# An eight-core kernel of four image layers: the attention's addition and the last norm's small operations move within VectorE's steps of the MLP pipeline

## Chip, cores and metric

The kernel runs on one Trainium2 chip with all eight cores. Each core runs the same program on its own data, and no core waits for another. The metric is the device time of one execution in microseconds (us), which is that of the slowest core. Inside a core, five engines work side by side and wait for each other through semaphores: TensorE (PE in the profile; PEld is its weight load), VectorE (DVE), ScalarE (ACT), GpSimd (POOL) and SyncE (SP), which issues the DMAs.

## What is computed

The input is 2 x 32 images of 128 x 128 pixels. Four layers follow, each of the form `x = x + layer(group_norm(x))`. Layers 0 and 1 are attention blocks with Fourier convolutions, layer 2 resamples with a filter, and layer 3 is a convolution over the full spectrum. The end of layers 0 and 1, cut from the reference:

```
attention = inorm(projd + xa, norm_g[1], norm_b[1])
an = inorm(attention, norm_g[2], norm_b[2])
m = fno_layer(an, wM0, ..., norm 3, act=True)      # spectral convolution + skip term, gelu
m = fno_layer(m, wM1, ..., norm 4, act=False)
output = inorm(m, norm_g[5], norm_b[5]) + attention
x = x + output
```

`inorm` normalizes each image by its own mean and variance. So the new x is the old x, plus the attention, plus the last norm of the second MLP convolution.

## The kernel before

A core holds the 32 images of its batch element in SBUF with one image row per partition: an image is a block of 128 columns. Four images are a *unit* of 512 columns, and there are NU = 8 units. The program is written out by hand for each engine, as one list of instructions, and the engines meet by counting semaphores; the order of the code is the order of work on each engine.

The end of a layer, from the attention's projection to the new x, is a software pipeline of 28 steps (`for i in range(STEPS)`, on all engines). The two convolutions of the MLP are NM = 16 items: item m below 8 is unit m of the first, from 8 on unit m - 8 of the second. In step i TensorE transforms item i - 3 (L1131) and item i - 4 (L1117), GpSimd and VectorE multiply item i - 4 by the weights (L1459, L1460 on VectorE, then two small operations on GpSimd), TensorE transforms item i - 5 back (L1155), ScalarE copies it (L826), VectorE takes statistics of item i - 6 on the spectrum (L1433), and TensorE makes the image of item i - 9 (L1144), which ScalarE normalizes (L850). Item i - 10 then gets its skip term on VectorE: four operations L1501 in the first convolution, followed by the gelu on ScalarE (L856), or one operation over 512 columns (L1581) and four statistics for the last norm (L411) in the second.

Each norm is worked out for two units at a time, with a round trip over the engines. In every odd step from 7 to 21, VectorE sums up the spectrum's statistics (L1439 to L1449), TensorE forms moments of them (`first_moments`, L1078 and L1080), VectorE reads these in the next step (L1469 or L1471), GpSimd takes the power -1/2 (L706), and VectorE makes the factors a step later (L1482 or L1483, L1488, L1494 or L1496). The attention's own norm has its rounds in steps 5 and 9; in the step behind, VectorE makes its factors (`attention_again`, L374 to L1417). The last norm has rounds q = 0 to 3 in steps 20, 22, 24, 26: TensorE averages the statistics (L333), VectorE prepares the variance (`dve_var_in`, L350 to L353), TensorE averages that (L339), VectorE reads it in the next step (L362), GpSimd takes the power, and VectorE makes the factors of two units (`second_factors`, L374 to L1511, four small operations that each wait for the one ahead). ScalarE then scales the eight images of the two units (L865), and GpSimd adds each unit to x (L731). The very last unit is added on VectorE (L1613). Then the next group norm starts with statistics on VectorE (L389).

`plus_attention(u)` adds unit u of the attention to x on VectorE, with four operations (L1516): x plus the attention's input times its scale. The attention's offset goes into the factors of the last norm. Its place before is the end of steps 17 to 24:

```
if 0 <= i - AHEAD - 14 < NU:
    plus_attention(i - AHEAD - 14)
```

On VectorE, `link` makes the next instruction wait until the one given has finished; an instruction without it may start while the one ahead ends.

Of the kernel before, what the change touches and what calls it, by code (L numbers as in the profile page):

```python
# [136 lines left out]
def build(nc, io):  # L137
# [6 lines left out]
    with ctx:  # L144
# [44 lines left out]
        ST = HP + 2 * HROW  # L189
# [255 lines left out]

        def powers(i):

            kinds = (("first", first_round(i - 1)), ("attention", attention_round(i - 1)), ("second", second_round(i - 1)), ("again", attention_round(i - 1)))
            return [(kind, k) for kind, k in kinds if k is not None]
# [144 lines left out]
        def _(gp):  # L594
# [29 lines left out]
            for L in range(NL):  # L624
# [83 lines left out]
                for i in range(STEPS):  # L708
# [47 lines left out]
        def _(act):  # L756
            act.wait_ge(S["eps_set"], 1)
            for L in range(NL):
# [60 lines left out]
                for i in range(STEPS):  # L819
# [37 lines left out]
                    if second_round(i - 1) is not None:  # L857
# [436 lines left out]
        def _(dve):  # L1294
# [17 lines left out]
            for L in range(NL):  # L1312
# [184 lines left out]

                def skip_term(m, n):
# [4 lines left out]
                def second_factors(q):  # L1503

                    dve.wait_ge(S["rstd_ready"], power_of(L, "second", q))
                    s5, c5 = S5 + 8 * (q % 2), C5 + 8 * (q % 2)
                    if q >= 2:

                        dve.wait_ge(S["out_ready"], NU * L + 2 * (q - 1))
# [13 lines left out]
                for i in range(STEPS):  # L1523
# [51 lines left out]
                    if odd:  # L1575
                        after(square)
                        spread(st)
                    if NU <= m < NM:
                        h, f = HH + 512 * (m % NU), FF + 512 * (m % NU)
                        dve.wait_ge(S["h_ready"], L * NM + m + 1)  # L1580
                        L_(v.scalar_tensor_tensor(col(h, 512), col(f, 512), par(L, P_M1S), col(h, 512), mult, add))  # L1581
                        last = image_stats(dve, h, 0, 4, ST + 48 * (m // 2 % 2) + 24 * (m % 2))
                        if m % 2 == 1:
                            last.then_inc(S["stats_taken"], 1)
                    if 1 <= i <= NU:
# [10 lines left out]
                    if second_round(i) is not None:  # L1596
                        q = second_round(i)
                        dve_var_in(dve, 8, ST + 48 * (q % 2), 48 + 8 * (q % 2))
# [153 lines left out]
```

## Time and profile before

| | |
|---|---|
| time, median of 3 runs | 1037.84 us (1036.3 to 1039.27) |
| the profiled execution | 1038.08 us, span of its slowest core 1036.3 us |
| spans of the eight cores | 1024.3 to 1036.3 us |
| busy share of the span | TensorE 73%, VectorE 57%, GpSimd 37%, ScalarE 25% |
| the chain that ended last | TensorE 54%, VectorE 27%, ScalarE 6% |

The span is the time from the first to the last instruction on a core. The chain that ended last is followed back from the last instruction, at each step to what released it; the shares say which engine the program waited for. The MLP pipeline of layer 0 ends at 346.37 us of core 7's span, where the next group norm starts, and that of layer 1 at 663.33 us.

### The profile page before, as it was taken

The page shows a single profiled execution, that of the slowest core. Times are in us where ns is not written, and L with a number is a line of the kernel's source. Part 1 is how long each engine was busy: PE and PEld are TensorE (multiplying, and loading weights), DVE is VectorE, ACT ScalarE, POOL GpSimd, SP SyncE. Part 2 cuts the span into 40 slices and gives each one's busy share as a digit, 9 for nine tenths or more (in the row PEclk, how much of TensorE's full clock was granted, in tenths as well). Part 3 has the DMA queues.
Part 4 walks back from the last instruction along what each step waited for, and adds up shares of the span by engine and source line. Part 5 has one row for each costly group of instructions (what it writes and reads, how often), then busy time and mean ns, then how long its engine had stood idle before and what let it go on. Part 6 is the DMA issues. An engine that isn't in the chain of part 4 may idle for free.

```text
span 1036.3 us, 20701 instructions; the slowest of 8 cores (1024.3 to 1036.3 us)
## 1 busy us (share of the span) xinstructions
PE 756.2 (73%) x8412; PEld 543.1 (52%) x8412; DVE 590.0 (57%) x1603; ACT 263.0 (25%) x639; POOL 388.0 (37%) x512
## 2 busy tenths in 40 slices
PE   0147799999986017779999996139599999379566
PEld 0145476689875016475669886113144444259564
DVE  3876768857588585948866679561021111624342
ACT  0022102223665203201223566302011111153000
POOL 5872338825534892508863644310000000410000
PEclk9986899989895559989999995569799999689888
DMA  8029111120000006821100000179422200127861
GB/s 215 4 82 125 41 33 49 44 72 2 2 2 1 0 0 117 96 53 40 48 21 2 3 2 1 15 202 198 118 67 66 68 1 2 37 47 146 162 123 29
DMA packets 84524, 60.47 MB, mean 58 GB/s; under 512 B 49032, under 2 KB 69676, under 8 KB 84300
## 3 DMA queue, kind: packets, MB, share of 16 engines
q1 hardware_dynamic: 84429, 59.14, 26.7%
q8 instruction: 67, 1.10, 0.4%
q14 instruction: 28, 0.23, 0.1%
HBM read 47.30 MB, written 8.86 MB: 54 GB/s over the span
## 4 chain that ended last, share of the span: by engine, by line
PE 54%; DVE 27%; ACT 6%; issue 4%; SPq 3%; DMA 3%; POOL 2%; DVEq 0%; ACTq 0%
PE bank L1174 5%; PE bank L1062 5%; PE bank L1192 4%; PE bank L1029 4%; DVE columns L1360 3%; DVE columns L416 3%; PE bank L1269 3%; PE bank L1251 3%; PE bank L1007 3%; PE bank L1131 3%; PE bank L1041 3%; DVE low_columns L389 2%; SPq L564 2%; DVE low_columns L411 2%; DMA x_rows<-scratch_x 2%
## 5 line engine op out<-in xcount | busy, mean ns | idle before, releaser
L694 POOL TENSOR_TENSOR columns<-columns 128x128 f32<-128x128 f32 (+1 forms) x272 | 121.1, 447 | 74.9 <-DVE columns L1410 72.8
L1410 DVE TENSOR_TENSOR columns<-bank,columns 128x384 f32<-128x384 f32 (+1 forms) x272 | 126.3, 536 | 16.5 <-PE bank L1029 16.4
L1621 DVE SCALAR_TENSOR_TENSOR columns<-bank,columns 128x512 f32<-128x512 f32 x40 | 26.1, 688 | 141.0 <-ACT columns L879 141.0
L1174 PE MATMUL bank<-x_rows,up_mats 120*128 120x512 f32 x160 | 77.7, 629 | 32.5 <-DMA x_rows<-scratch_x 32.5
L596 POOL TENSOR_TENSOR columns<-columns 128x132 f32<-128x132 f32 (+4 forms) x76 | 62.3, 820 | 101.4 <-DVE columns L1460 91.5
L333 PE MATMUL bank<-low_columns 128*128 128x8 f32 (+2 forms) x72 | 16.0, 343 | 104.5 <-DVE low_columns L389 58.7
L751 POOL MEMSET columns<- 128x12544 f32 x1 | 10.6, 10551 | 202.8 <-DVE low_columns L1626 202.8
L333 PEld LDWEIGHTS bank<-low_columns 128*128 128x128 f32 x72 | 14.3, 278 | 106.6 <-DVE low_columns L411 47.2
L1174 PEld LDWEIGHTS bank<-x_rows,up_mats 120*128 120x128 f32 x160 | 29.9, 197 | 75.0 <-issue 59.9
L1029 PE MATMUL bank<-columns,low_columns 96*128 96x384 bf16 (+1 forms) x272 | 63.5, 330 | 6.3 <-DVE columns L1410 2.0
L706 POOL TENSOR_TENSOR low_columns<-low_columns 128x8 f32<-128x8 f32 (+1 forms) x32 | 64.0, 2004 | 9.6 <-DVE low_columns L362 7.3
L1062 PE MATMUL bank<-columns 128*32 128x128 f32 (+1 forms) x1632 | 58.1, 276 | 1.1 <-POOL columns L694 1.1
L850 ACT ACTIVATE columns<-bank,low_columns 128x128 f32<-128x128 f32 x128 | 48.3, 458 | 26.3 <-PE bank L1144 18.1
L1360 DVE TENSOR_TENSOR columns<-columns,bank 128x1024 f32<-128x1024 f32 x44 | 50.2, 1210 | 3.3 <-PE bank L987 3.3
L879 ACT ACTIVATE columns<-bank 128x512 f32<-128x512 f32 x40 | 22.2, 600 | 112.4 <-PE bank L1179 112.4
L1192 PE MATMUL bank<-columns 128*32 128x512 f32 x448 | 49.9, 594 | 0.0
L1062 PEld LDWEIGHTS bank<-columns 128*32 128x32 f32 x1632 | 40.0, 110 | 13.6 <-ACT columns L815 9.2
L1144 PE MATMUL bank<-low_columns,columns 66*128 66x128 f32 x256 | 43.6, 325 | 0.0
L1029 PEld LDWEIGHTS bank<-columns,low_columns 96*128 96x128 bf16 x272 | 21.7, 99 | 41.1 <-DVE columns L1410 35.3
L1131 PE MATMUL bank<-low_columns,columns 128*128 128x128 f32 x256 | 38.4, 295 | 6.3 <-ACT columns L856 6.2
L411 DVE BATCH_NORM_STATS2 low_columns<-columns 128x6 f32<-128x128 f32 x192 | 40.5, 279 | 1.2
L987 PE MATMUL bank<-columns 128*32 128x256 f32 x432 | 30.5, 424 | 14.2 <-DVE columns L1360 14.0
(203 smaller groups left out, 1571.5 us busy)
## 6 DMA issues: line engine op xcount, KB each, us to landing
x_rows<-scratch_x SPq DMA_DIRECT2D x24, 418.8 KB
columns<-in_w3r SPq DMA_DIRECT2D x12, 520.0 KB, 11.7
columns<-in_w3i SPq DMA_DIRECT2D x12, 520.0 KB, 13.4
columns<-scratch_xb SPq DMA_DIRECT2D x32, 192.0 KB
scratch_xn<-columns SPq DMA_DIRECT2D x2, 2048.0 KB, 10.2
columns<-scratch_xn SPq DMA_DIRECT2D x8, 512.0 KB, 11.4
low_columns<-in_w3r SPq DMA_DIRECT2D x4, 520.0 KB, 11.6
low_columns<-in_w3i SPq DMA_DIRECT2D x4, 520.0 KB, 13.4
```

The costliest lines, as they stand in the source:

```text
L411: last = nc.vector.bn_stats(sb[:, st + 6 * j:st + 6 * j + 6], sb[:, src + n * 128:src + n * 128 + 128])
L596: link(nc.gpsimd.tensor_tensor(o, a, b_, op), gp, "pool")
L694: nc.gpsimd.tensor_tensor(form(1), form(0), form(1), add).then_inc(S["comb_ready"], 1)
L706: nc.gpsimd.tensor_tensor(r, r, at(ROOT, [[0, n]]), ALU.pow).then_inc(S["rstd_ready"], 1)
L850: last = nc.scalar.activation(sb[:, o + 128 * n:o + 128 * n + 128], bank[(3, 5)[m % 2]][:, 128 * n:128 * n + 128], ACT.Identity, bias=sb[: ...
L1029: mm(bank[REP[r]][:, 0:3 * KY * nk], sb[0:96, SEL:SEL + 512].bitcast(bf16)[:, 128 * c:128 * c + 128], moving, start=True, stop=True).then_ ...
L1062: last = mm(bank[3 + 3 * (kk % 2)][32 * r:32 * r + 32, n * part:n * part + n], sb[:, at_ + 32 * c:at_ + 32 * c + 32], at(BX + 384 * (k % N ...
L1131: last = mm(bank[0][:, 128 * j:128 * j + 128], sb[:, o:o + 128], cst(C_FA, 128), start=True, stop=True)
L1174: mm(bank[k % 4][:, :], up_mats[0:3 * RX, 128 * shifts:128 * shifts + 128], at_part(x_rows, BLK * (k % (2 * NB)) + 3 * shifts, [[NP_, 4], ...
L1192: last = mm(bank[4][32 * block_:32 * block_ + RY, :], back(1 if block_ == 0 else 0, dq), at(o, [[NP_, 4], [1, W]]), start=dq == 0, stop=dq ...
L1360: last = v.tensor_tensor(at(ZZ + 3072 * (k % 2) + 1024 * f, [[32, 32], [1, 32]]), at(X2 + NI * (j + KJ * f), [[0, 32], [1, 32]]), pat(j // ...
L1410: v.tensor_tensor(sb[:, o:o + n], bank[(0, 1, 2, 7)[c % 4]][:, 0:n], sb[:, x:x + n], mult).then_inc(S["bx_ready"], 1)
```

## The change

The addition of the attention's units moves. `PLUS` gives the step of each unit: units 0 to 4 stand at the ends of steps 10, 12, 14, 16 and 18, and units 5 to 7 inside `second_factors` of steps 21, 23 and 25, two additions ahead of the factors and one behind each of the first two operations. `second_factors` has three operations instead of four, since two additions of constants become one. The three operations that prepare the variance of the last norm (`second_deviation`, `second_square`, `second_spread`) stand between the statistics of the same step instead of behind them. At the end of the layer ScalarE scales one unit less, and VectorE scales the last unit itself before it adds it; the counts of `out_ready` follow from that. The diff, cut:

```diff
+        PLUS = (10, 12, 14, 16, 18, 21, 23, 25)
...
-                            gp.wait_ge(S["out_ready"], NU * L + k + 1)
+                            gp.wait_ge(S["out_ready"], (NU - 1) * L + k + 1)
...
-                        for k in (2 * q, 2 * q + 1):
+                        for k in (2 * q, 2 * q + 1)[:2 if q < NU // 2 - 1 else 1]:
...
+                def second_deviation(q):
+
+                    dve.wait_ge(S["mean_ready"], nth("var_in"))
+                    o, st = 48 + 8 * (q % 2), ST + 48 * (q % 2)
+                    v.tensor_copy(col(MN + o, 8), bank[7][:, MEAN + o:MEAN + o + 8])
+                    return mark(v.tensor_tensor(at(DV, double), at(st + 1, [[6, 8], [3, 2]]), pat(7, MEAN + o, [[1, 8], [0, 2]]), sub))
...
-                def second_factors(q):
-
+                def second_factors(q, u):
+
+                    s5, c5 = col(S5 + 8 * (q % 2), 8), col(C5 + 8 * (q % 2), 8)
+                    r, mean = col(RS + 48 + 8 * (q % 2), 8), col(MN + 48 + 8 * (q % 2), 8)
+                    if u is not None:
+                        plus_attention(u, 0, 2)
                     dve.wait_ge(S["rstd_ready"], power_of(L, "second", q))
...
-                    affine(dve, L, P_G + 5, P_B + 5, 8, s5, c5, None, 48 + 8 * (q % 2))
-                    v.tensor_tensor(col(c5, 8), col(c5, 8), col(C1 + 8 * q, 8), add).then_inc(S["out_factors"], 1)
-
-                def plus_attention(u):
-
-                    for n in range(4 * u, 4 * u + 4):
+                    scale = mark(v.tensor_scalar(s5, r, par(L, P_G + 5), None, mult))
+                    if u is not None:
+                        plus_attention(u, 2, 3)
+                    after(scale)
+                    offset = mark(v.scalar_tensor_tensor(c5, mean, -1.0, s5, mult, mult))
+                    if u is not None:
+                        plus_attention(u, 3, 4)
+                    after(offset)
+                    v.scalar_tensor_tensor(c5, c5, par(L, P_B + 5), col(C1 + 8 * q, 8), add, add).then_inc(S["out_factors"], 1)
+
+                def plus_attention(u, n0=0, n1=4):
+
+                    for n in range(4 * u + n0, 4 * u + n1):
...
+                        z = mark(v.scalar_tensor_tensor(col(h, 512), col(f, 512), par(L, P_M1S), col(h, 512), mult, add))
+                        st2 = ST + 48 * (m // 2 % 2) + 24 * (m % 2)
+                        if q is not None:
+                            deviation = second_deviation(q)
+                        after(z)
+                        image_stats(dve, h, 0, 2, st2)
+                        if q is not None:
+                            after(deviation)
+                            square2 = second_square(q)
+                        last = image_stats(dve, h + 256, 0, 2, st2 + 12)
...
-                        second_factors(measured)
-                    if 0 <= i - AHEAD - 14 < NU:
-                        plus_attention(i - AHEAD - 14)
+                        second_factors(measured, PLUS.index(i) if i in PLUS else None)
+                    elif i in PLUS:
+                        plus_attention(PLUS.index(i))
                 k = NU - 1
-                dve.wait_ge(S["out_ready"], NU * (L + 1))
+                dve.wait_ge(S["out_factors"], NU // 2 * (L + 1))
+                L_(scale_images(HH, HH, 4 * k, 4 * k + 4, S5 + 12, C5 + 12))
                 v.tensor_tensor(col(XR + 512 * k, 512), col(XR + 512 * k, 512), col(HH + 512 * k, 512), add).then_inc(S["x_done"], 1)
```

How this stands in the engines' lists follows at three places. The first is VectorE at the border of steps 10 and 11. A row is line, operation, output and input tile, size, and a count of equal ones. Before:

```order
L375 SCALAR_TENSOR_TENSOR low_columns<-low_columns 128x16
L377 TENSOR_SCALAR low_columns<-low_columns 128x16
L1416 TENSOR_TENSOR low_columns<-low_columns 128x16
L1417 TENSOR_TENSOR low_columns<-low_columns 128x16
L1482 SCALAR_TENSOR_TENSOR low_columns<-low_columns 128x8
```

The changed kernel at the same place, where its line numbers differ (L1418 and L1419 are L1416 and L1417 of before, L1545 is L1516, L1484 is L1482):

```order
L375 SCALAR_TENSOR_TENSOR low_columns<-low_columns 128x16
L377 TENSOR_SCALAR low_columns<-low_columns 128x16
L1418 TENSOR_TENSOR low_columns<-low_columns 128x16
L1419 TENSOR_TENSOR low_columns<-low_columns 128x16
L1545 SCALAR_TENSOR_TENSOR low_columns<-columns,low_columns 128x128 x4
L1484 SCALAR_TENSOR_TENSOR low_columns<-low_columns 128x8
```

Unit 0 now stands between the attention's last small operation and the first operation of step 11. The second place is VectorE from the end of step 19 to the start of step 21. Before:

```order
L1460 TENSOR_TENSOR columns<-bank,low_columns 128x132
L1516 SCALAR_TENSOR_TENSOR low_columns<-columns,low_columns 128x128 x4
L1471 TENSOR_SCALAR low_columns<-bank 128x8
L1433 BN_STATS low_columns<-columns 66x6 x4
L1581 SCALAR_TENSOR_TENSOR columns<-columns,low_columns 128x512
L411 BN_STATS low_columns<-columns 128x6 x4
L350 COPY low_columns<-bank 128x8
L351 TENSOR_TENSOR low_columns<-low_columns,bank 128x16
L352 TENSOR_TENSOR low_columns<-low_columns 128x16
L353 SCALAR_TENSOR_TENSOR low_columns<-low_columns 128x16
L1516 SCALAR_TENSOR_TENSOR low_columns<-columns,low_columns 128x128 x4
L362 TENSOR_SCALAR low_columns<-bank 128x8
```

The changed kernel (L1462, L1473, L1435, L1611 are L1460, L1471, L1433, L1581; L1506 to L1515 are the variance's operations L350 to L353):

```order
L1462 TENSOR_TENSOR columns<-bank,low_columns 128x132
L1473 TENSOR_SCALAR low_columns<-bank 128x8
L1435 BN_STATS low_columns<-columns 66x6 x4
L1611 SCALAR_TENSOR_TENSOR columns<-columns,low_columns 128x512
L1506 COPY low_columns<-bank 128x8
L1507 TENSOR_TENSOR low_columns<-low_columns,bank 128x16
L411 BN_STATS low_columns<-columns 128x6 x2
L1510 TENSOR_TENSOR low_columns<-low_columns 128x16
L411 BN_STATS low_columns<-columns 128x6 x2
L1515 SCALAR_TENSOR_TENSOR low_columns<-low_columns 128x16
L362 TENSOR_SCALAR low_columns<-bank 128x8
```

Both units are gone, and the variance's operations stand between the statistics (L411). The third place is VectorE from the end of step 21's statistics to step 22, where the factors of the last norm are made. Before:

```order
L374 TENSOR_SCALAR low_columns<-low_columns 128x8
L375 SCALAR_TENSOR_TENSOR low_columns<-low_columns 128x8
L377 TENSOR_SCALAR low_columns<-low_columns 128x8
L1511 TENSOR_TENSOR low_columns<-low_columns 128x8
L1516 SCALAR_TENSOR_TENSOR low_columns<-columns,low_columns 128x128 x4
```

The changed kernel (the last factor, L1540, is what ScalarE waits for; before it was L1511):

```order
L1545 SCALAR_TENSOR_TENSOR low_columns<-columns,low_columns 128x128 x2
L1532 TENSOR_SCALAR low_columns<-low_columns 128x8
L1545 SCALAR_TENSOR_TENSOR low_columns<-columns,low_columns 128x128
L1536 SCALAR_TENSOR_TENSOR low_columns<-low_columns 128x8
L1545 SCALAR_TENSOR_TENSOR low_columns<-columns,low_columns 128x128
L1540 SCALAR_TENSOR_TENSOR low_columns<-low_columns 128x8
```

The unit stood behind the factors and now stands ahead of them and between them.

## Rows read from the trace of the kernel before

**Rows 1.** The cores: span, mean granted TensorE clock as a share of full speed

```profile
core 7: 1036.3 us, clock 0.860
```

**Rows 2.** Chain that ended last, layer 1, steps 11 to 13: start us, us, what

```profile
585.82 0.23 DVE low_columns L1482
...
587.58 0.16 DVE low_columns L1442
...
588.26 0.18 DVE low_columns L1449
...
588.48 0.39 PE bank L1078 x2
...
597.20 0.39 PE bank L1078 x2
```

**Rows 3.** Chain that ended last, layer 1, steps 19 to 23

```profile
621.67 0.25 DVE low_columns L1442
...
624.28 1.32 DVE low_columns L1516 x4
...
632.53 0.88 DVE low_columns L411 x4
...
634.25 0.04 ACT columns L865
...
637.53 1.35 POOL low_columns L731
...
640.56 0.24 DVE low_columns L1483
```

**Rows 4.** Window of core 7: length, busy time of each engine, granted clock, DMA share

```profile
615.00:663.00 48.00, 27.28 (x194) 24.30 (x193) 36.34 (x150) 27.00 (x72) 25.33 (x20) 0.61 0.00 1
```

**Rows 5.** Chain that ended last, layer 1, step 23 to the next group norm

```profile
643.69 1.05 DVE low_columns L1516 x4
...
659.37 3.21 ACT columns L865 x8
...
663.33 6.31 DVE low_columns L389 x32
```

**Rows 6.** Timeline of VectorE, layer 1; in brackets the idle time before, and its releaser

```profile
585.57 0.18 DVE L1417 TENSOR_TENSOR low_columns<-low_columns 128x16 f32<-128x16 f32 x1
...
594.55 0.23 DVE L1482 SCALAR_TENSOR_TENSOR low_columns<-low_columns 128x8 f32<-128x8 f32 x1 [1.41 <-ACT columns L826]
...
603.26 0.23 DVE L1482 SCALAR_TENSOR_TENSOR low_columns<-low_columns 128x8 f32<-128x8 f32 x1 [2.23 <-ACT columns L826]
```

**Rows 7.** Timeline of TensorE, layer 0, core 7, steps 11 to 13

```profile
268.92 0.59 PE L1078 MATMUL bank<-low_columns 66*128 66x8 f32 x2
...
280.05 0.39 PE L1078 MATMUL bank<-low_columns 66*128 66x8 f32 x2
```

**Rows 8.** Timeline of VectorE, layer 0, core 7, step 11

```profile
266.57 0.16 DVE L1449 SCALAR_TENSOR_TENSOR low_columns<-low_columns 66x16 f32<-66x16 f32 x1
```

**Rows 9.** Timeline of core 0, layer 0, step 11

```profile
264.21 0.16 DVE L1449 SCALAR_TENSOR_TENSOR low_columns<-low_columns 66x16 f32<-66x16 f32 x1
...
264.43 0.39 PE L1078 MATMUL bank<-low_columns 66*128 66x8 f32 x2
```

**Rows 10.** Timelines of TensorE, core 7, step 20 of layer 0 and of layer 1

```profile
311.69 1.02 PE L339 MATMUL bank<-low_columns 128*128 128x8 f32 x4 [1.06 <-DVE low_columns L353]
...
628.63 1.02 PE L339 MATMUL bank<-low_columns 128*128 128x8 f32 x4 [1.43 <-DVE low_columns L353]
```

**Rows 11.** Timeline of GpSimd, layer 1, step 27

```profile
661.10 1.26 POOL L731 TENSOR_TENSOR low_columns<-low_columns,columns 128x512 f32<-128x512 f32 x1 [2.71 <-ACT columns L865]
```

**Rows 12.** Timeline of ScalarE, layer 1, step 24

```profile
646.84 1.48 ACT L850 ACTIVATE columns<-bank,low_columns 128x128 f32<-128x128 f32 x4
```

**Rows 13.** Timeline of VectorE, layer 1, step 25

```profile
649.03 0.74 DVE L1581 SCALAR_TENSOR_TENSOR columns<-columns,low_columns 128x512 f32<-128x512 f32 x1
...
651.31 0.23 DVE L374 TENSOR_SCALAR low_columns<-low_columns 128x8 f32<-128x8 f32 x1 [0.63 <-POOL low_columns L706]
```

More of the change, by code:

```diff
@@ L1496, in first_offset, with second_square, second_spread @@
                         v.tensor_scalar(c3, c3, par(L, P_B + 4), par(L, P_BM1), add, add).then_inc(S["first_factors"], 1)
+                double = [[2, 8], [1, 2]]
+                def second_deviation(q):
[3 more added lines that the diff above has]
+                    return mark(v.tensor_tensor(at(DV, double), at(st + 1, [[6, 8], [3, 2]]), pat(7, MEAN + o, [[1, 8], [0, 2]]), sub))
+                def second_square(q):
+                    return mark(v.tensor_tensor(at(SQ, double), at(DV, double), at(DV, double), mult))
+                def second_spread(q):
+                    o, st = 48 + 8 * (q % 2), ST + 48 * (q % 2)
+                    v.scalar_tensor_tensor(at(VS + 2 * o, double), at(st + 2, [[6, 8], [3, 2]]), 1 / 64, at(SQ, double), mult, add).then_inc(S["var_in"], 1)
                 def skip_term(m, n):
@@ L1501, in skip_term @@
                     return v.scalar_tensor_tensor(col(HH + 128 * n, 128), col(XA + 128 * n, 128), col(MS2 + n, 1), col(HH + 128 * n, 128), mult, add)
-                def second_factors(q):
+                def second_factors(q, u):
[3 more added lines that the diff above has]
+                        plus_attention(u, 0, 2)
                     dve.wait_ge(S["rstd_ready"], power_of(L, "second", q))
-                    s5, c5 = S5 + 8 * (q % 2), C5 + 8 * (q % 2)
                     if q >= 2:
-                        dve.wait_ge(S["out_ready"], NU * L + 2 * (q - 1))
-                    affine(dve, L, P_G + 5, P_B + 5, 8, s5, c5, None, 48 + 8 * (q % 2))
-                    v.tensor_tensor(col(c5, 8), col(c5, 8), col(C1 + 8 * q, 8), add).then_inc(S["out_factors"], 1)
-                def plus_attention(u):
-                    for n in range(4 * u, 4 * u + 4):
+                        dve.wait_ge(S["out_ready"], (NU - 1) * L + 2 * (q - 1))
+                    scale = mark(v.tensor_scalar(s5, r, par(L, P_G + 5), None, mult))
[9 more added lines that the diff above has]
+                    for n in range(4 * u + n0, 4 * u + n1):
                         v.scalar_tensor_tensor(sb[:, XR + 128 * n:XR + 128 * n + 128], sb[:, XA + 128 * n:XA + 128 * n + 128], sb[:, S1 + n:S1 + n + 1],
@@ L1577, in _ @@
                         spread(st)
+                    q = second_round(i)
                     if NU <= m < NM:
@@ L1580, in _ @@
                         dve.wait_ge(S["h_ready"], L * NM + m + 1)
-                        L_(v.scalar_tensor_tensor(col(h, 512), col(f, 512), par(L, P_M1S), col(h, 512), mult, add))
-                        last = image_stats(dve, h, 0, 4, ST + 48 * (m // 2 % 2) + 24 * (m % 2))
+                        z = mark(v.scalar_tensor_tensor(col(h, 512), col(f, 512), par(L, P_M1S), col(h, 512), mult, add))
[8 more added lines that the diff above has]
+                        last = image_stats(dve, h + 256, 0, 2, st2 + 12)
                         if m % 2 == 1:
                             last.then_inc(S["stats_taken"], 1)
+                        if q is not None:
+                            after(square2)
+                            second_spread(q)
+                    elif q is not None:
+                        after(second_deviation(q))
+                        after(second_square(q))
+                        second_spread(q)
                     if 1 <= i <= NU:
@@ L1595, in _ @@
                         dve_var_in(dve, 16, ST + 96 * hf, 16 * hf)
-                    if second_round(i) is not None:
-                        q = second_round(i)
-                        dve_var_in(dve, 8, ST + 48 * (q % 2), 48 + 8 * (q % 2))
                     if 0 <= i - AHEAD - 1 < NM:
```

## Prediction, made before the changed kernel ran

> **What bounds the kernel now.** I read the cores first. Eight cores work independently, and the time is that of the slowest, core 7, with a span of 1036.3 us [rows 1]. The profiled execution took 1038.08 us, so 1.8 us lie outside the span, and it is 0.24 us above the median of 1037.84. Then I read the chain that ended last through the MLP pipeline of both layers, the only place that the change touches. In layer 1 it has two parts. Up to step 17 it is a closed loop over two steps: TensorE's moments (L1078), its DFTs, ScalarE's copies, VectorE's statistics, and back to the moments. One round takes 597.20 - 588.48 = 8.72 us [rows 2]. From step 18 on VectorE has no pause and is the chain nearly alone. From step 21 the chain goes in a circle: the factors of the last norm, eight scalings on ScalarE, an addition and a power on GpSimd, and back to VectorE [rows 3]. In this second part TensorE's mean granted clock is 0.61 of 2.4 GHz, so much of it lies at the 1.2 GHz level [rows 4].
>
> So three things are to be asked. What is taken from VectorE counts in steps 18 to 20. What is taken in steps 21 to 26 counts only where no other engine ends the wait. What is added up to step 17 is free only if it fits into a pause.
>
> **Part 1: units 0 to 4 of the attention's addition go to steps 10, 12, 14, 16, 18.** A unit is four additions (L1516). They take 1.05 us when GpSimd is quiet [rows 5] and 1.32 us beside GpSimd's small additions [rows 3]. In steps 14 and 16 VectorE waits 2.23 us after its products, in step 12 of layer 1 1.41 us [rows 6]; a unit fits, just so in step 12, and without these pauses it would cost its 1.32 us each time. Step 18 held a unit before and holds one now.
>
> Step 10 has no pause behind it. VectorE starts L1417, its last small operation, at 585.57 [rows 6] and is free some 0.09 us later (an estimate: half of its 0.18, as the next operation starts while one ends), and the first operation of step 11 (L1482) stands at 585.82 [rows 2]. With a unit in between, L1482 moves to 585.66 + 1.05 = 586.71, 0.89 us later. It is in the closed loop: L1449 ends at 588.44 and the moments start at 588.48, so the loop carries the delay to step 17. **Cost +0.9 us in layer 1.** In layer 0 core 7 had the lower clock there: the moments start at 268.92, while L1449 had ended at 266.57 + 0.16 = 266.73 [rows 7, 8]. There 2.2 us of slack hide the 0.9. That is not the rule: on core 0, layer 0, the moments start 0.22 us behind the start of L1449 [rows 9], as in layer 1. Bounds for step 10: 0 to +1.2 us a layer (1.32 instead of 1.05).
>
> **Part 2: steps 19 and 20 lose their units.** VectorE reaches step 20 by 1.32 us earlier [rows 3] and finishes there another 1.3 us earlier: a unit of 1.05 is gone, and three small operations of the variance now stand between statistics. An operation that waits for the one ahead takes longer: L1442 holds the chain for 0.25 us where it stands alone and for 0.16 us between other operations [rows 2, 3]. I take 0.3 us for the three.
>
> Here a page speaks against the change. The Trainium skill, "VectorE: DVE Perf Modes", section "The DRAIN you can't avoid", says that a run of VectorE operations gets no faster by leaving out the semaphores between them, since the pipeline empties after each anyway. By that rule interleaving gains nothing; by the two rows of L1442 it gains about 0.1 us an operation. What follows rests on the rows.
>
> The next step starts with L362, which needs TensorE's variance matmul L339. TensorE was idle only 1.43 us before it in layer 1 and 1.06 us in layer 0 [rows 10], and what it does ahead of it doesn't hang on the units, so L339 can't move up further: the 2.6 us that VectorE saves are cut to **-1.4 and -1.1 us**. The rest turns into a wait of VectorE for TensorE.
>
> **Part 3: units 5 to 7 go into the factors of steps 21, 23, 25.** Before, the last of four statistics of step 21 ends at 632.53 + 0.88 = 633.41, VectorE goes on 0.09 us ahead of that, and ScalarE starts scaling at 634.25 [rows 3], 0.93 us later; the unit came behind. Now two additions (0.53) stand ahead of the factors, the other two (0.53) between them, and the factors have three operations instead of four (0.4 together, at 0.1 to 0.2 each): 1.46 us. The factors come 0.53 to 0.57 us later against the statistics; I take 0.55. At ScalarE's start that leaves -1.4 + 0.55 = -0.85 in layer 1.
>
> The eight scalings, GpSimd's addition at 637.53 (1.35 us) and a power pass this on to L1483 at 640.56 [rows 3]; -0.1 comes from no unit running beside the addition (1.26 where it is alone [rows 11]): -0.95. VectorE's own units of steps 21 and 22 are gone, but L1483 ended a wait for GpSimd even before, so the 3 us freed there turn into a longer wait. In step 23 the factors again lose 0.55: -0.4. In step 25 the last unit's addition waited for VectorE's own attention unit and began at 649.03, while its input on ScalarE was ready at 646.84 + 1.48 = 648.32 [rows 12, 13]. That pause of 0.7 goes: about -1.05. The 0.55 counts no third time, since the factors waited 0.63 us for GpSimd's power before [rows 13]. So **-1.05 us** at the scalings of step 25, carried through GpSimd to step 27. In layer 0 the same steps start from -1.1 and end at about **-0.8**. Bounds: 0 (all given back) and -1.75 (no second delay).
>
> **Part 4: the end.** The last factors take three operations instead of four: -0.25. From the start of the eight scalings at 659.37 to the next norm at 663.33 it is 3.96 us; the scalings end at 662.58, and VectorE's addition takes the other 0.75 [rows 5]. Now ScalarE scales four images, and GpSimd's addition ends the layer: it starts 661.10 - 659.37 = 1.73 us behind and takes 1.26 [rows 11], about 3.05 us with the hand-over: -0.9 at best. VectorE scales four images itself (not shown on this path; the four additions of a unit bound it, 1.05 and 1.32) and adds (0.75), so it is done at about 2 us and isn't the last. But its addition falls on the start of GpSimd's, and such operations stretch each other by 0.3 (a unit's 1.05 and 1.32): I take -0.75 with bounds -0.5 and -0.9.
>
> **The sum.** Layer 1: -1.05 - 0.25 - 0.75 + 0.9 = -1.15. Layer 0 of core 7: -0.8 - 0.25 - 0.75 = -1.8, and -0.9 on a core where step 10 costs its 0.9. On core 7 that is -2.95, so 1038.08 - 2.95 = 1035.1; if the slowest core pays step 10 twice, -2.05 and 1036.0. Against the median both lie 0.24 lower, at 1034.9 and 1035.8. I say **1035.2 us**. Everything behind the layers (loads, resampling, the last layer) shifts with it. A measurement of this kernel tells about 0.3%, 3.1 us, from no change; the border is at 1034.7, and the forecast lies just inside.
>
> **Rivals.**
> *The freed time is worth more.* If TensorE holds 2.4 GHz through step 20, L339 (1.02 us at the lower level [rows 10]) and the matmuls ahead of it end earlier, and L362 follows VectorE: up to 1.2 us more than the -1.4. I count 0.75 a layer, which all later steps carry: 1035.2 - 1.5 = 1033.7. For it: the clock falls in just this stretch. Against: the change makes TensorE no busier ahead of step 20. Chance 0.27.
> *The freed time is given back.* If the shift at L339 is under 0.9 us on the slowest core, the two delays of 0.55 eat it, and only the pause of step 25 (0.7) and the end (1.0) count: -0.8 a layer after step 10, or -0.2 where the pause is given back too: 1036.5 to 1037.5. Chance 0.2.
> *Interleaving gains nothing*, as the page's rule would have it. Then the factors of steps 21, 23 and 25 come another 0.3 us later each, all carried on, and both layers lose 0.9: 1035.2 + 1.8 = 1037.0. The rows of L1442 speak against it. Chance 0.04.
> *Slower: step 10 brings the clock down.* Core 7 shows the price in layer 0: a round at the lower clock takes 280.05 - 268.92 = 11.13 us [rows 7], 2.4 more than 8.72, and the moments start 2.35 us behind the start of L1449 instead of 0.22, 2.1 more. TensorE now waits 0.9 us more in step 11, shortly after a pause for ScalarE. If the clock falls there on the slowest core and stays down for the three rounds to step 17, that costs 2.1 + 3 x 2.4 = 9.3, less the 0.9 that it hides: 1035.2 + 8.4 = 1043.6. It decides once two rounds run so (6.0 us net, 1041.2); one round alone (3.6) ends at no change. Against it: on core 7 the lower clock lasted about one round. Chance 0.07.
>
> **How the numbers follow.** The forecast itself, 1034.2 to 1036.5, has 0.42. With the two cases that give time back it reaches to 1037.5, with the higher clock down to 1033; the three runs shown spread by 1.5 us to either side of their median. The range is 1031.8 to 1038.8, with less than 0.2 outside. Faster by over 0.3%: the higher clock and a third of the forecast's, 0.41. Slower: 0.08. Within it: 0.51.
>
> **What the profile will show.** Right: in layer 1 L1482 of step 11 stands some 1.15 us behind L1417 (0.25 before), and the moments directly behind L1449; VectorE waits for L339 in step 21, and about 3 us for GpSimd in step 23; the last eight scalings are four, and the next norm starts about 3.05 us behind their start, released by GpSimd; from step 18 to the next norm it is 2 us shorter. Wrong: a pause of TensorE in steps 12 to 17 that a unit on VectorE ends, GpSimd's small additions so slow beside the units that TensorE waits for them, or a layer's end released by VectorE.

## The result, and the profile after

The changed kernel takes 1045.48 us (median of the runs compared; 1042.72 to 1045.77), the kernel before 1038.46 in the same series. The ratio is 1.0063 with a 95% interval of 1.004 to 1.0086: slower by some 6.5 us, where 1035.2 was forecast. Executions in which four of the eight cores ran over 1% longer than the other four at a lower clock are left out of all comparisons (one of four here, 1068.41 us).

Line numbers of the changed kernel lie 2 higher for most of what the prediction names (L1417 is L1419, L1078 is L1080); the attention's unit is L1545, the last addition L1656. The cores after, span and clock, answer to [rows 1]; core 4 is the slowest:

```profile
core 4: 1043.7 us, clock 0.849
...
core 6: 1034.2 us, clock 0.852
```

I cut each core's trace at the first statistics of each group norm (L389) and the first matmul of each MLP (L1092, L1090 before) and averaged over the eight cores. The spans grow from 1029.0 to 1038.0 us. Layer 0 up to its MLP adds 0.3 (204.0 to 204.3), its MLP 0.5 (124.5 to 125.0), **layer 1 from its group norm to its MLP 6.4** (192.4 to 198.8), its MLP 1.2 (122.3 to 123.5) and all behind it 0.7. So most of the loss is in a place that the change doesn't touch. Each kernel has one profiled execution, so such counts and means are over its eight cores.

First the places that it does touch. VectorE's timeline on core 4 (in brackets the idle time before, and its releaser), which answers to [rows 6]: the group norm behind layer 0, then layer 1 with steps 10, 21 and 23 and its end:

```profile
352.58 0.82 DVE L352 TENSOR_TENSOR low_columns<-low_columns 128x64 f32<-128x64 f32 x1
...
589.36 0.18 DVE L1419 TENSOR_TENSOR low_columns<-low_columns 128x16 f32<-128x16 f32 x1
589.45 1.13 DVE L1545 SCALAR_TENSOR_TENSOR low_columns<-columns,low_columns 128x128 f32<-128x128 f32 x4
590.50 0.22 DVE L1484 SCALAR_TENSOR_TENSOR low_columns<-low_columns 128x8 f32<-128x8 f32 x1
...
633.71 0.17 DVE L362 TENSOR_SCALAR low_columns<-bank 128x8 f32<-128x8 f32 x1 [2.17 <-PE bank L339]
...
645.01 0.23 DVE L1485 TENSOR_SCALAR low_columns<-low_columns 128x8 f32<-128x8 f32 x1 [3.09 <-POOL low_columns L708]
...
666.35 6.30 DVE L389 BATCH_NORM_STATS2 low_columns<-low_columns 128x6 f32<-128x128 f32 x32 [1.18 <-POOL low_columns L733]
```

L1484 stands 590.50 - 589.36 = 1.14 us behind L1419 (forecast 1.15). VectorE waits for L339 in step 21 and 3.09 us for GpSimd in step 23 (forecast about 3), and GpSimd's addition ends the layer. ScalarE's last four scalings on the same core:

```profile
663.33 1.65 ACT L867 ACTIVATE columns<-columns,low_columns 128x128 f32<-128x128 f32 x4 [3.71 <-DVE low_columns L1540]
```

The norm stands 666.35 - 663.33 = 3.02 us behind their start (forecast 3.05; 3.96 before). From the moments of step 17 to the next norm it is 1.8 us shorter in layer 0 and 1.6 in layer 1 on most cores (forecast 1.8 and about 2). These signs came about nearly as forecast. Now TensorE's timeline of core 1, layer 0, from step 11 on, which answers to [rows 7, 9]:

```profile
265.89 0.39 PE L1080 MATMUL bank<-low_columns 66*128 66x8 f32 x2 [1.00 <-DVE low_columns L1451]
...
270.14 1.97 PE L1157 MATMUL bank<-low_columns,columns 64*66 64x128 f32 x16
...
276.01 1.10 PE L1157 MATMUL bank<-low_columns,columns 64*66 64x128 f32 x16
277.04 0.39 PE L1080 MATMUL bank<-low_columns 66*128 66x8 f32 x2
```

Behind a pause of 1.00 us the same 16 matmuls take 1.97 us, then again 1.10. The granted clock falls to 0.50, the 1.2 GHz level, 2.3 us behind the start of TensorE's moments (L1080) and stays there for most of the round, which takes 277.04 - 265.89 = 11.15 us instead of 8.72. I call a round behind step 11 of over 10 us a *long round*. By the starts of the moments on all cores there are 10 in 16 cases (7 in layer 0, 3 in layer 1), before 2 in 16. In nine of the ten the clock falls 1.5 to 2.3 us behind the start of the moments, before in none.

Of the 6.4 us of layer 1's attention 5.1 lie in one loop, the *score loop* (23.4 to 28.5 us in the mean; 0.7 lie ahead of it and 0.5 behind it): TensorE (L989, L987 before) accumulates over products that VectorE (L1362, L1360 before) makes, with 216 matmuls, and does 40 others between them, 256 in all. Windows over it, on the slowest core of each kernel (window, length, busy time of PE, PEld, DVE, ACT and POOL with counts, granted clock, DMA share, GB/s), of before and then of after:

```profile
418.24:441.65 23.41, 21.90 (x256) 11.48 (x256) 22.18 (x21) 5.10 (x6) 11.12 (x6) 0.94 0.84 107
417.60:420.95 3.35, 2.71 (x24) 1.13 (x24) 3.35 (x4) 1.08 (x1) 2.24 (x1) 0.50 1.37 147
421.05:441.65 20.60, 19.09 (x232) 10.29 (x232) 19.37 (x19) 3.92 (x6) 9.52 (x5) 1.00 0.74 100
```

```profile
416.67:445.54 28.87, 27.57 (x256) 15.57 (x256) 22.38 (x21) 5.09 (x6) 11.09 (x6) 0.74 0.49 78
411.00:414.75 3.75, 0.00 (x0) 0.00 (x0) 3.75 (x3) 1.64 (x1) 2.06 (x1) 1.00 1.20 124
414.85:431.80 16.95, 15.13 (x107) 10.32 (x111) 11.95 (x11) 2.62 (x3) 3.43 (x1) 0.50 0.88 133
431.95:445.54 13.59, 12.29 (x156) 5.13 (x145) 12.25 (x12) 2.48 (x3) 9.48 (x5) 1.00 0.09 20
```

VectorE's work is the same (22.2 and 22.4 us). TensorE pauses 5.82 us ahead of the loop in both kernels, waiting for VectorE's first products, and in both the clock falls in that pause: before at 417.57, 0.67 us ahead of the loop, after at 414.81, 1.86 us ahead. Before, it is back after 24 matmuls; after, it stays at 0.50 for 107, though TensorE is busy nearly all the time. Then VectorE waits for TensorE. The pages show it for both layers together (idle time and what ended it at the end of a row), before and after; in this loop of layer 1 alone the waits add up to 0.42 and 5.70 us:

```profile
L1360 DVE TENSOR_TENSOR columns<-columns,bank 128x1024 f32<-128x1024 f32 x44 | 50.2, 1210 | 3.3 <-PE bank L987 3.3
```

```profile
L1362 DVE TENSOR_TENSOR columns<-columns,bank 128x1024 f32<-128x1024 f32 x44 | 50.5, 1212 | 11.5 <-PE bank L989 11.5
```

The first 32 loops seen, two kernels with eight cores and two layers, fall into three groups: 15 take 23.4 us, 4 take 26, 13 take 28.7 to 29.1. In layer 0 both kernels have all three. In layer 1 all eight cores before were in the first group, none after.

Two theories, then. **"Moment"**: layer 0's MLP has another length, so layer 1 reaches the loop at another point of time against the falls of the clock, and that alone decides. **"End of the layer"**: the new order there (GpSimd's addition last, its weight work beside the norm) makes something in the loop late.

### The profile page after: what moved, and what is told of

Read it like the earlier page. It is cut to its first block, busy times and chain, and to the rows that moved or that the text cites. A ratio compares the mean times of both kernels' runs of the same rounds, so it can differ in the third digit from the quotient of the medians.

```text
span 1043.7 us, 20693 instructions; the slowest of 8 cores (1034.2 to 1043.7 us)
## 1 busy us (share of the span) xinstructions
PE 768.9 (74%) x8412; PEld 549.8 (53%) x8412; DVE 585.5 (56%) x1603; ACT 259.7 (25%) x631; POOL 387.2 (37%) x512
## 4 chain that ended last, share of the span: by engine, by line
PE 57%; DVE 24%; ACT 5%; issue 4%; SPq 3%; DMA 3%; POOL 3%; DVEq 0%; ACTq 0%; POOLq 0%
PE bank L1176 6%; PE bank L1064 5%; PE bank L1031 4%; PE bank L1194 4%; DVE columns L416 3%; PE bank L1271 3%; PE bank L1253 3%; PE bank L1009 3%; PE bank L989 3%; PE bank L1043 3%; DVE low_columns L389 2%; PE bank L1133 2%; SPq L566 2%; DMA x_rows<-scratch_x 2%; ACT columns L867 2%
## 5 line engine op out<-in xcount | busy, mean ns | idle before, releaser
L1664 DVE SCALAR_TENSOR_TENSOR columns<-bank,columns 128x512 f32<-128x512 f32 x40 | 26.1, 688 | 144.0 <-ACT columns L881 144.0
L1362 DVE TENSOR_TENSOR columns<-columns,bank 128x1024 f32<-128x1024 f32 x44 | 50.5, 1212 | 11.5 <-PE bank L989 11.5
L989 PE MATMUL bank<-columns 128*32 128x256 f32 x432 | 35.3, 482 | 13.1 <-DVE columns L1362 12.8
L1146 PE MATMUL bank<-low_columns,columns 66*128 66x128 f32 x256 | 43.2, 323 | 0.0
L411 DVE BATCH_NORM_STATS2 low_columns<-columns 128x6 f32<-128x128 f32 x192 | 41.0, 280 | 1.0
```

Source lines behind the costliest of these rows:

```text
L989: last = mm(bank[4][32 * r:32 * r + 32, 0:256], at(X2 + NI * (tf + j), [[1, 32]]), sb[:, o:o + 256], start=j + f == 0, stop=j == KJ - 1 an ...
L1362: last = v.tensor_tensor(at(ZZ + 3072 * (k % 2) + 1024 * f, [[32, 32], [1, 32]]), at(X2 + NI * (j + KJ * f), [[0, 32], [1, 32]]), pat(j // ...
```

## The experiments

Ratios are against the kernel before, with 95% intervals; microseconds are medians of the runs compared.

**The kernel before, started late into layer 1.**

```diff
+                    if L == 0 and q == NU // 2 - 1:
+                        for f in range(3):
+                            v.tensor_tensor(col(50240 + 512 * f, 512), col(XA, 512), col(XA, 512), add)
```

> The kernel before, with three additions of 512 columns into free columns (about 0.7 us each, 2.1 us together) ahead of the last factors of layer 0, so that layer 1 starts later and nothing else changes; the results stay the same. Theory 'moment': TensorE's clock falls shortly before layer 1's score loop (the matmuls of L989 after, L987 before) in both kernels, and it depends only on the moment at which the loop is reached for how long it stays down. Then here, too, the loop takes 26 to 29 us at a clock of 0.70 to 0.83 on most cores instead of 23.4 us at 0.93, and the time is 2.1 + 5 to 7 longer: 1045 to 1048 us. Theory 'end of the layer': it is the new order there (GpSimd's addition last, its work on the weights beside the group norm) that makes the loop slow. Then the loop stays at 23.4 us here and the time is 1040.5 us.

Measured: 1047.99 us, 1.010 (1.0075 to 1.0124). The score loop of layer 1 takes 28.9 to 29.1 us on seven cores and 23.5 on one. Core 7:

```profile
413.74:442.61 28.87, 28.87 (x256) 15.81 (x256) 22.45 (x21) 5.10 (x6) 11.07 (x6) 0.69 0.61 82
```

Nothing of the change is in this kernel, so the change's own order isn't needed for the loss; a shift of some 2 us does it (layer 0's MLP took 125.4 us on most cores instead of 123.6), and costs about 8 beside itself. In the profiled execution layer 1's attention took 198.3 us in the mean instead of 192.4, which is 5.9 of that; most of the rest lies behind it.

**The changed kernel with the end of the layer as before.**

```diff
...
-                dve.wait_ge(S["out_factors"], NU // 2 * (L + 1))
-                L_(scale_images(HH, HH, 4 * k, 4 * k + 4, S5 + 12, C5 + 12))
+                dve.wait_ge(S["out_ready"], NU * (L + 1))
```

The lines cut let ScalarE scale all eight images again and set the counts of `out_ready` back.

> The changed kernel with the end of the layer as before (ScalarE scales all eight images, VectorE only adds the last unit, with the counts that belong to it); the rest of the change stays. Theory 'end of the layer': layer 1's score loop is back at 23.4 us and 0.93, and the time falls by 5 us or more, to 1039 us. Theory 'moment': the end takes about 0.75 us longer again, which moves the group norm of layer 1 but not back to where it was; the loop stays at 26 to 29 us, and the time is 1044 to 1047 us.

Measured: 1044.05 us, 1.007 (1.0049 to 1.0091). The time is what "moment" expected, but not the loops: six cores are back at 23.4 to 23.5 us, two at 28.9, core 7 among them, which ends last. Cores 6 and 7:

```profile
412.04:435.53 23.49, 22.34 (x256) 11.94 (x256) 22.27 (x21) 5.09 (x6) 11.09 (x6) 0.92 0.60 96
```

```profile
418.65:447.53 28.88, 28.80 (x256) 15.81 (x256) 22.47 (x21) 5.09 (x6) 11.08 (x6) 0.70 0.57 73
```

I had judged the size of the shift wrongly, so this run doesn't tell the theories apart. It does measure the end: from the moments of step 21 to the next norm 31.37 us instead of 30.45, so the new end is worth 0.93 us. It also shows a price of it: from the group norm of layer 1 to the first transform of its attention it is 39.4 us, as before, and 39.9 in the changed kernel, where L352 took 0.82 us (above) and before 0.37.

**The changed kernel, its end untouched, a little later.**

```diff
+                    if L == 0 and q == NU // 2 - 1:
+                        v.tensor_tensor(col(50240, 512), col(XA, 512), col(XA, 512), add)
+                        v.tensor_tensor(col(50752, 256), col(XA, 256), col(XA, 256), add)
```

> The changed kernel, its layer's end untouched, with two additions into free columns (512 and 256 columns, about 1.1 us together) ahead of the last factors of layer 0. Theory 'moment': the run with the end of the layer put back moved the group norm by 0.9 us and had the loop at 23.4 us on six cores; a delay of that size alone does the same, so the loop takes 23.4 to 23.6 us on most cores, which more than pays for the delay there: these cores leave layer 1 about 4.4 us earlier; a core on which the clock did not fall behind step 11 in layer 0 comes to a bad moment instead and keeps 29 us. Theory 'end of the layer': the loop stays at 29 us on all cores, and the time is 1.1 us longer, 1046.5 us.

Measured: 1041.44 us, 1.002 (1.0004 to 1.0035), some 4 us faster than without the added work (1.0063). Seven cores have the loop at 23.4 to 23.5 us. Core 0, the only one without a long round in layer 0, keeps 28.87, as expected of such a core. Cores 6 and 0:

```profile
412.59:436.00 23.41, 22.07 (x256) 11.67 (x256) 22.19 (x21) 5.09 (x6) 11.12 (x6) 0.93 0.72 105
```

```profile
415.24:444.11 28.87, 27.58 (x256) 15.60 (x256) 22.37 (x21) 5.09 (x6) 11.07 (x6) 0.74 0.62 80
```

Work of some 1 us that nobody needs makes the kernel faster, with the new end in place: "end of the layer" falls.

**TensorE kept busy ahead of the loop**, in the changed kernel and in the one before:

```diff
                 xb(0)
                 xb(1)
+                for _ in range(6):
+                    mm(bank[4][:, :], cst(C_ONE, 128), cst(0, 512), start=True, stop=True)
```

> The changed kernel with six matmuls that nobody reads (128 x 512, constants, into the bank that the score loop then overwrites) in TensorE's pause of 5.8 us ahead of the score loop, in layers 0 and 1; the results stay the same. Theory 'moment': the pause is what the clock falls in; with TensorE busy the loop takes 23.4 us or little more on all cores and in both layers, at a clock above 0.9. That takes 5.5 us from layer 1 and up to 5.6 us from layer 0 on the cores that had 26 to 29 us there: 1034 to 1040 us. Theory 'end of the layer', where the loop waits for VectorE's or GpSimd's products: no change, 1045 us.

> The kernel before with the same six matmuls. Theory 'moment': layer 1's loop is at 23.4 us already; in layer 0 it goes to 23.4 us from 26.0 us on core 7, the slowest, and from 28.7 us on others: about -2.6 us, 1035 to 1037 us. The difference between the changed kernel with these matmuls and this one is then what the change is worth without the score loop: by the parts measured inside the MLP (+0.9 at step 10, +2.4 for a round at the lower clock where it falls, -1.8 from step 17 to the group norm) between -1.8 and +3 us. Theory 'end of the layer': no change, 1038 us.

Measured: the changed kernel 1038.43 us, 1.0008 (0.9993 to 1.0023); the kernel before 1037.03 us, 0.9989 (0.9974 to 1.0004). In both, all 16 loops take 23.4 us. Core 5 of the changed kernel, layer 1:

```profile
412.59:436.00 23.41, 20.64 (x256) 11.17 (x256) 22.20 (x21) 5.09 (x6) 11.12 (x6) 1.00 0.58 90
```

So the pause is what the clock falls in. Holding TensorE busy there gives the changed kernel 6 to 7 us back, the other about 1. Without the loop's lottery the changed kernel is still 1.4 us slower by the medians, though the two intervals overlap, instead of faster. A long round is there in 15 of 16 cases, against 2 in the kernel before with the same matmuls. But only in 4 of these 15 did the clock fall behind the moments; in 11 it had fallen before, 0.2 to 0.7 us behind a wait of 1.89 us for ScalarE that both kernels have (shown below). So the pause that unit 0 makes does not explain these 11.

**Step 10 alone, in the kernel before.**

```diff
-                    if 0 <= i - AHEAD - 14 < NU:
-                        plus_attention(i - AHEAD - 14)
+                    if i == 10 or 1 <= i - AHEAD - 14 < NU:
+                        plus_attention(0 if i == 10 else i - AHEAD - 14)
```

> The kernel before with one edit: unit 0 of the attention's addition stands at the end of step 10 instead of step 17; nothing else of the change. If that place is what brings the clock down, the moments come 3.79 us behind L1417 instead of 2.90, and the round behind step 11 takes 10.3 to 11.2 us on most cores of layer 0 and some of layer 1 (two of 16 in the kernel before). Layer 0's MLP is then 3.3 us longer less what step 17 gives back (0 to 1.3 us). Theory 'moment' for the score loop of layer 1: a shift of 2 to 3.3 us; by the pattern of the cores so far a shift of 2 us is bad (29 us) and one of 3.3 us good (23.4 us). Time 1041 us if good, 1046 us if bad.

Measured: 1043.50 us, 1.0057 (1.0033 to 1.0081). A long round on all eight cores of layer 0 and five of layer 1; layer 0's MLP takes 126.7 us instead of 123.6. The score loop of layer 1 is at 23.4 us on all eight cores, the good case, yet the time is not 1041: in the profiled execution the part behind layer 1 took 377.2 us in the mean instead of 372.9. Of these 4.3 us 3.4 lie behind the last group norm, and they go with the granted clock. Core 7, then core 2, in the last layer:

```profile
930.00:975.00 45.00, 44.08 (x873) 43.74 (x874) 18.92 (x45) 10.44 (x32) 0.00 (x0) 0.82 0.59 121
```

```profile
930.00:975.00 45.00, 39.10 (x791) 38.04 (x788) 18.12 (x43) 10.44 (x32) 0.00 (x0) 0.97 0.62 123
```

Six cores were at 0.82 to 0.83 there; from the last group norm to their end they took 155.0 to 159.5 us, cores 2 and 3 152.4 and 151.0, and the kernel before 152.2 to 154.4. This lies far from the edit, and what brought that clock down is open.

That the unit's place brings the clock down is shown. In ten of the 13 long rounds the clock fell 1.5 to 2.3 us behind the start of the moments. Over the five kernels with unit 0 at the end of step 10 this happened in 36 of 80 cases, over the five without it there, and without matmuls in step 11, in none of 80.

**The unit ahead of the factors it delayed.** In step 10 VectorE waits for GpSimd's power ahead of the attention's factors; unit 0 fits there:

```diff
+                    if i == PLUS[0]:
+                        plus_attention(0)
                     if moved_hf is not None:
                         dve.wait_ge(S["rstd_ready"], power_of(L, "attention", moved_hf))
...
-                    elif i in PLUS:
+                    elif i in PLUS[1:]:
```

> The changed kernel, with the attention's unit 0 still in step 10 but ahead of the attention's own factors, where VectorE waits 2.67 us for GpSimd, instead of behind them. For the MLP: TensorE's moments come 2.90 us behind L1419 again instead of 3.79, and if it was that pause of 0.9 us that let the clock fall, the round behind step 11 takes 8.72 us instead of 11.15 on nearly all cores; layer 0's MLP then takes 121.8 us instead of 125.1. If the clock falls there for another reason, it still does in 10 of 16. For the score loop of layer 1, theory 'moment': the group norm now comes 1.8 us earlier than in the kernel before, again another moment, and by the pattern of the cores so far a bad one: 26 to 29 us. The time then is 1040 to 1044 us, the 3.3 us of layer 0 and some of layer 1 won back, and no faster than before.

Measured: 1039.83 us, 1.0026 (1.0007 to 1.0046), just under the 1040 to 1044 expected, and by the ratio faster than the changed kernel (1.0063, 1.004 to 1.0086; the two intervals touch). VectorE on core 3, layer 0:

```profile
262.54 1.12 DVE L1545 SCALAR_TENSOR_TENSOR low_columns<-columns,low_columns 128x128 f32<-128x128 f32 x4
265.37 0.42 DVE L374 TENSOR_SCALAR low_columns<-low_columns 128x16 f32<-128x16 f32 x1 [1.71 <-POOL low_columns L708]
```

The unit is free to within 0.1 us. In layer 0 seven cores have 2.80 us from L1419 to the moments, no long round, and an MLP of 121.7 to 121.8 us, as expected. In layer 1 five cores still have a long round, which was not expected; there the clock fell 0.4 to 0.7 us behind a wait for ScalarE, ahead of the moments. The score loop came to three cores at 28.9 us and to five at 23.4 to 23.5; I had expected 26 to 29 on all.

**The same with the six matmuls.**

> The same with the six matmuls ahead of the score loop, so that neither of the two losses is left. If both causes are right, the loop takes 23.4 us everywhere, no round behind step 11 is longer than 8.72 us but on a core or two, and each layer's MLP is 1.6 to 1.8 us shorter than in the kernel before with the six matmuls (1037.3 us): 1033 to 1035 us, faster than both kernels. If something else in the change costs time, it is not under 1036 us.

Measured: 1035.71 us, 0.997 (0.9955 to 0.9985), the first version faster than before, but above the 1033 to 1035 expected. Five long rounds of 16 remain, where one or two were expected. TensorE on core 5, layer 0, shows where the clock is already low:

```profile
257.87 1.82 PE L1135 MATMUL bank<-low_columns,columns 128*128 128x128 f32 x8 [1.89 <-ACT columns L858]
```

These eight matmuls take 1.16 us at the higher clock. They stand behind a wait of 1.89 us for ScalarE, which both kernels have.

**That wait filled too**, in this version and in the kernel before:

```diff
+                    if i == 11:
+                        for _ in range(3):
+                            mm(bank[7][:, 256:512], cst(C_ONE, 128), cst(0, 256), start=True, stop=True)
                     if 0 <= i - AHEAD < NM:
```

> The changed kernel with unit 0 ahead of the attention's factors and the six matmuls ahead of the score loop, and three more matmuls that nobody reads (128 x 256, constants, 0.45 us each) in step 11, where TensorE waits 1.9 us for ScalarE. In the run without the three, the round behind step 11 was longer than 8.72 us in 5 of 16 cases, and the clock had fallen within 0.3 us of that wait. If the wait is what it falls in, no round or one in 16 is longer now, the cores that had it leave each layer 2.4 to 5 us earlier, and the time is 1031 to 1034 us. If the fall there comes from something else (the pause at the moments), it stays at about 5 of 16 and the time at 1034 to 1036 us.

> The kernel before with the same matmuls at both places. With the clock held at both, what is left between this and the changed kernel with the same matmuls and unit 0 moved is what the rest of the change is worth in VectorE's own work: 1.6 to 1.8 us a layer inside the MLP, less 0.45 us in the group norm behind each, so 2.3 to 3.2 us. This one: 1034 to 1036 us.

Measured: the changed kernel with all three edits **1031.62 us, 0.992 (0.9894 to 0.9947)**; the kernel before with the matmuls 1036.38 us, 0.996 (0.9932 to 0.9988), a little over the 1034 to 1036 expected. No long round in either, in 32 cases. TensorE on core 1 of the first, layer 0, step 11:

```profile
257.37 1.56 PE L1126 MATMUL bank<-low_columns 128*128 128x256 f32 x6
259.33 1.16 PE L1138 MATMUL bank<-low_columns,columns 128*128 128x128 f32 x8 [0.40 <-ACT columns L858]
```

The wait is 0.40 us, and L1138 at the higher clock. Between the two lie 4.8 us, more than the 2.3 to 3.2 expected. Layer 0's MLP differs by 2.1 us in the mean (121.6 and 123.75), layer 1's by 4.1 (119.3 and 123.4): there six cores of the changed kernel also took 43.2 us instead of 45.7 from the start of the MLP up to L1419 of step 10. The window of one of them, core 0, and that of core 3 of the kernel before with the matmuls:

```profile
529.55:572.74 43.19, 42.04 (x469) 38.02 (x470) 28.44 (x122) 18.01 (x38) 18.95 (x22) 1.00 0.01 2
```

```profile
529.39:575.08 45.69, 44.61 (x468) 40.65 (x469) 27.39 (x118) 17.90 (x38) 18.83 (x22) 0.93 0.01 2
```

The clock is at 1.00 on the six and at 0.93 on all eight cores of the other kernel. So in the profiled executions, whose spans differ by 6.6 us in the mean, 2.0 us of layer 1's 4.1 are a third place in which the clock fell in one kernel and not in the other, and not work saved.

## Why the prediction was wrong

**The step that failed** is the way the sum carries its terms on: "Everything behind the layers (loads, resampling, the last layer) shifts with it." Each layer's gain or loss went to the end unchanged, and layer 1's attention, which lies between the two terms, was put at no change. It did not just shift with layer 0's end; it grew by 6.4 us in the mean, 5.1 of them in the score loop, which went from 23.4 to 28.9 us on seven cores. A delay that holds nothing of the change produced this in the kernel before, another took it away from the changed one, and matmuls in the pause ahead of the loop ended it on all cores. The prediction read the trace only where the change was made, and no rival had this loss.

**Part 1** was mis-sized. "Cost +0.9 us in layer 1" was right as VectorE's delay: from L1419 to the moments 3.79 us instead of 2.90. But step 10 cost +0.9 and a long round, +2.4, in 10 of 16 cases instead of 2: 0.9 + 2.4 x 8/16 = 2.1 us a layer in the mean. The rival "step 10 brings the clock down" was the right mechanism with its right price, and got 0.07. What spoke against it, that the lower clock "lasted about one round", was true; one round by itself it put at no change (3.6). Layer 0's MLP shows that round: 125.1 us instead of 123.6 on most cores. On these cores it is that +1.5, with 0.45 in the group norm behind it, which moved layer 1's loop. That the rival's 1043.6 lies near the measured time is luck: it counted three rounds at the lower clock in the MLP, and most of the loss was in layer 1's attention.

**Parts 2 to 4** held in the main. From step 17's moments to the next norm layer 0 gained 48.73 - 46.93 = 1.8 us, as forecast. Layer 1 gained 1.6 where 2.05 had been forecast, and 1.0 on two cores. Of this the new end is 0.93, where 0.75 was forecast with 0.9 as the best case. The run with the old end kept the shorter last factors, so their 0.25 belongs to the rest: Parts 2 and 3 and these factors gave about 0.9 in layer 0 (forecast 0.8 + 0.25) and 0.7 in layer 1 (forecast 1.05 + 0.25). What was not priced is the 0.45 us that the end cost the group norm of layer 1. In the second rival a sum is off: where the pause is given back too, -1.0 + 0.9 is -0.1 a layer, not -0.2; nothing hangs on it.

**Interleaving.** In step 21 of layer 1 on core 4 VectorE goes on behind the last statistic with the first additions of the unit, and ScalarE starts on the finished factors:

```profile
637.34 0.60 DVE L1545 SCALAR_TENSOR_TENSOR low_columns<-columns,low_columns 128x128 f32<-128x128 f32 x2
```

```profile
638.84 3.19 ACT L867 ACTIVATE columns<-columns,low_columns 128x128 f32<-128x128 f32 x8 [1.72 <-DVE low_columns L1540]
```

That is 638.84 - 637.34 = 1.50 us, forecast 1.46. By the rule of the Trainium skill ("VectorE: DVE Perf Modes", "The DRAIN you can't avoid") that the prediction had as a rival it would have been 0.3 more; the trace speaks against it here.

Two errors added up: +1.5 instead of -0.9 in layer 0 on most cores, and what that shift set off. With TensorE held busy at both places and unit 0 moved, the changed kernel is 4.8 us faster by the medians; in the profiled executions 2.0 us of the difference are the clock at the start of layer 1's MLP. No run holds the clock at both places with unit 0 where the change put it, so none shows what the change as predicted is worth then.

## What to carry to other kernels

A gain or a delay of 1 to 3 us is not carried to the end unchanged when a stretch behind it starts with TensorE in a pause: look for such pauses ahead of loops that run just at the other engine's pace, also far from the edit, and compare the granted clock there over all cores. If cores already disagree there, as in layer 0 of the kernel before (granted clock 0.69 to 0.94), the stretch can go either way in the next version. Hold TensorE busy through the pause in both versions before judging a small edit, and put added work into an engine's wait ahead of the factors it would delay, not behind them.

## What was not expected of the hardware

Once at its lower level, the clock could stay there for 17 us in which TensorE was busy for 15.13 of 16.95. The traces also show which arrivals are the bad ones. Seven kernels have no matmuls in the pause, 112 loops in all, and the time from the clock's fall to the loop's first matmul sorts them without exception: with the fall 0.39 to 0.85 or 3.08 to 3.79 us ahead, the loop took 23.4 to 23.5 us; with 0.85 to 1.6 us, 25.9 to 26.1; with 1.66 to 2.97 us, 28.7 to 29.1. Why the clock stays down so long in the last group is not shown. The Trainium skill, "TensorE: Matmul & The Clock Gate", Part 1, "What's actually happening", says that the hardware's counting runs freely and does not restart with the kernel. The runs agree: the same instructions with the same pause ahead took 23.4 us at one point of time and 28.9 at another.
